# A state-space mixer with a feed-forward part: the feed-forward part cut into blocks and placed inside the last block's operand stage

### What does this kernel compute?

```python
x = x + mixer(layernorm(x))      # projections, convolution, a two-component recurrence over
                                 # 32 heads x 32 states along time, gate, output projection
x = x + ffn(layernorm(x))

def ffn(x, W1, b1, W2, b2, scale):          # W1 512 x 128, W2 128 x 512
    lt = x[:, 1:17]                         # 16 tokens of the normalised x
    even, odd = lt[:, ::2], lt[:, 1::2]
    m1 = outer products of the first 4 pairs,  as 512 x 128
    m2 = outer products of the last 4 pairs,   as 128 x 512
    h = gelu(x @ (W1 + scale * m1).T + b1)
    return h @ (W2 + scale * m2).T + b2
```

### What does the change do?

The feed-forward part goes by the eight blocks of 256 tokens (`u`). Statistics of blocks 0 to 5 are taken on ScalarE, each two blocks later, and their square roots and scales during the last recursion; block 6 and block 7 take theirs on VectorE. Outer products, transposes, hidden layer, Gelu and back projection of blocks 0 to 4 are placed between the `scale`, `chunk_inputs` and `scores` of the last block's operand stage, those of 5 and 6 between its last scores, that of 7 at the end. Residual and bias are now preloaded into PSUM by matmuls with the identity, and the result goes into `x1` by a copy. In the last block `mask_scores(b, 0)` stands behind the next three steps of `operands`, and the scores of the second half are masked in two parts.

```diff
-            residual_rows(NB - 1)
-            sp.wait_ge(w_mm, 16 * NB)
+            sp.wait_ge(w_mm, 16 * NB - 8 + max(LAST_USE[2:]))
             sp.dma_start(w1, a["w1"]).then_inc(ffn_w, 16)
             sp.dma_start(w2, a["w2"]).then_inc(ffn_w, 16)
             sp.dma_start(b2b, a["b2"].partition_broadcast(P)).then_inc(ffn_w, 16)
             sp.dma_start(b1, a["b1"]).then_inc(ffn_w, 16)
             sp.dma_start(scale, a["scale"].partition_broadcast(P)).then_inc(ffn_w, 16)
-            sp.wait_ge(ln2, 2 * EARLY + 3)
-            sp.dma_start(lt[0:1, :].rearrange("o (t d) -> o t d", d=DM), xn2[1:17, 0, :]).then_inc(lt_moved, 16)
+            sp.wait_ge(d_mm, 2 * NB)
+            sp.wait_ge(val_mm, NB)
+            sp.wait_ge(norm_act, 1)
+            for i in range(2):
+                sp.dma_start(lt[i][0:1, :].rearrange("o (t d) -> o t d", d=DM),
+                             xn2[1 + 8 * i:9 + 8 * i, 0, 0, :]).then_inc(lt_moved, 16)
+            residual_rows(NB - 1)
             yd = a["y"].rearrange("(i p) d -> p i d", p=P)
-            for f in range(FG):
-                sp.wait_ge(o_step, 2 * (f + 1))
-                sp.dma_start(yd[:, 4 * f:4 * f + 4, :], yout[:, 4 * f:4 * f + 4, :]).then_inc(stored, 16)
-            sp.wait_ge(stored, 16 * FG)
+            for u in range(NB):
+                sp.wait_ge(o_step, u + 1)
+                sp.dma_start(yd[:, 2 * u:2 * u + 2, :], x1[:, 2 * u:2 * u + 2, :]).then_inc(stored, 16)
+            sp.wait_ge(stored, 16 * NB)
...
-            def outputs_local(b):
-                pe.wait_ge(gm_ready, 3 * b + 3)
-                pe.wait_ge(sv_ready, 2 * b + 2)
-                for half in range(2):
-                    pe.matmul(ps[:, 5, TB * half:TB * half + TB], ident[:, :], SV[:, half, :], start=(half == 0), stop=False)
+            def outputs_local(b, halves=(0, 1)):
+                if 0 in halves:
+                    pe.wait_ge(sv_ready, 2 * b + 2)
+                    pe.wait_ge(gm_ready, 3 * b + 2)
+                    for half in range(2):
+                        pe.matmul(ps[:, 5, TB * half:TB * half + TB], ident[:, :], SV[:, half, :], start=(half == 0), stop=False)
+                if 1 in halves:
+                    pe.wait_ge(gm_ready, 3 * b + (3 if b + 1 < NB else 4))
                 for c in range(CH):
-                    for g in range(G):
-                        gc = g * CH + c
-                        mm = pe.matmul(out_rows(g, c), ub[:, gc, :], GM[gc // HG][:, gc % HG, :], start=False, stop=False)
-                mm.then_inc(local_mm, 1)
+                    for gh in halves:
+                        for g in range(4 * gh, 4 * gh + 4):
+                            gc = g * CH + c
+                            mm = pe.matmul(out_rows(g, c), ub[:, gc, :], GM[gh][:, gc % HG, :], start=False, stop=False)
+                if 1 in halves:
+                    mm.then_inc(local_mm, 1)
...
+            def outer_products():
+                def token(t):
+                    i = (t - 1) % 8
+                    return lt[(t - 1) // 8][0:1, DM * i:DM * i + DM]
+                pe.wait_ge(lt_moved, 32)
+                pe.wait_ge(raw_ready, 16 * NB)
+                for r in range(4):
+                    pe.matmul(ps[:, 7, DM * r:DM * r + DM], token(2 + 2 * r), token(1 + 2 * r), start=True, stop=True)
+                pe.wait_ge(gate_ready, NB)
+                for r in range(4):
+                    out = ps[:, 6, :].rearrange("p (q o) -> p q o", q=4)[:, :, 32 * r:32 * r + 32]
+                    mm = pe.matmul(out, token(10 + 2 * r), token(9 + 2 * r).rearrange("o (k q) -> o q k", q=4),
+                                   start=True, stop=True)
+                mm.then_inc(outer, 1)
+            def turn_tokens(u):
+                pe.wait_ge(x1_ready, NB if u + 1 < NB else NB + 1)
+                if u:
+                    pe.wait_ge(h_ready, 4 * u - 2)
+                if u < UA:
+                    pe.wait_ge(norm_act, 2 * u + 2)
+                else:
+                    pe.wait_ge(norm_dve, 2 * (u - UA) + 2)
+                for i in range(2):
+                    mm = pe.transpose(ps[:, 6 if u else 4, DM * i:DM * i + DM], xn2[:, u % 3, i, :], ident[:, :])
+                mm.then_inc(turned2, 1)
+            def hidden(u):
+                pe.wait_ge(copied2, u + 1)
+                if u == 0:
+                    pe.wait_ge(ffn_ready, 2)
+                for hb in range(4):
+                    if u:
+                        pe.wait_ge(h_ready, 4 * u - 2 + 2 * (hb // 2))
+                    pe.matmul(ps[:, 6 + hb // 2, TB * (hb % 2):TB * (hb % 2) + TB], w1[:, P * hb:P * hb + P],
+                              xn2T[:, TB * u:TB * u + TB], start=True, stop=True).then_inc(h_mm, 1)
+            def back(u):
+                if u == 0:
+                    pe.wait_ge(ffn_w, 80)
+                else:
+                    pe.wait_ge(o_step, u)
+                out = ps[:, 4, 0:TB]
+                pe.matmul(out, ident[:, :], x1_flat[:, TB * u:TB * u + TB], start=True, stop=False)
+                pe.matmul(out.rearrange("p (i d) -> p i d", d=DM), ident[:, :],
+                          b2b.unsqueeze(1).broadcast_to([P, 2, DM]), start=False, stop=False)
+                for hb in range(4):
+                    pe.wait_ge(h_ready, 4 * u + hb + 1)
+                    for i in range(2):
+                        mm = pe.matmul(out[:, DM * i:DM * i + DM], hT[:, u % 2, hb, P * i:P * i + P],
+                                       w2[:, hb, :], start=False, stop=(hb == 3 and i == 1))
+                mm.then_inc(o_mm, 1)
...
+            def last_half(b):
+                outer_products()
+                scale(b, 2)
+                turn_tokens(0)
+                scale(b, 3)
+                hidden(0)
+                turn_tokens(1)
+                back(0)
+                scale(b, 4)
+                hidden(1)
+                chunk_inputs(b, 0)
+                scale(b, 5)
+                inputs_moved(b, 0)
+                turn_tokens(2)
+                scores(b, 0, 0)
+                back(1)
+                scores(b, 0, 1)
+                scale(b, 6)
+                hidden(2)
+                turn_tokens(3)
+                back(2)
+                scale(b, 7)
+                scores(b, 0, 2)
+                hidden(3)
+                scores(b, 0, 3)
+                turn_tokens(4)
+                back(3)
+                hidden(4)
+                back(4)
+                chunk_inputs(b, 1)
+                turn_tokens(5)
+                inputs_moved(b, 1)
+                scores(b, 1, 0)
+                hidden(5)
+                scores(b, 1, 1)
+                back(5)
+                turn_tokens(6)
+                scores(b, 1, 2)
+                outputs_local(b, (0,))
+                hidden(6)
+                scores(b, 1, 3)
+                back(6)
+                outputs_local(b, (1,))
+                outputs_state(b, 0)
+                outputs_state(b, 4)
+                projection(b)
+                turn_tokens(NB - 1)
+                hidden(NB - 1)
+                back(NB - 1)
...
             def chunk_inputs(b, gh):
                 act.wait_ge(k_mm, 2 * b + gh + 1)
                 act.wait_ge(kin_mm, 2 * b + gh)
+                if b >= 2:
+                    act.wait_ge(ln_var, 2 * b - 2)
                 act.activation(kraw[:, :, :], ps[:, 5, :].rearrange("p (a m) -> p a m", m=4 * DH),
...
+            def token_stats(u):
+                act.wait_ge(x1_ready, u + 2)
+                for i in range(2):
+                    t = 2 * u + i
+                    act.activation(kraw[:, 4 * i:4 * i + 4, :].rearrange("p a m -> p (a m)"), x1[:, t, :], ACT.Identity,
+                                   scale=-1.0 / DM, accum_out=ln_mv[:, t, 0:1]).then_inc(ln_sum, 1)
+                for i in range(2):
+                    t = 2 * u + i
+                    act.wait_ge(ln_sum, t + 1)
+                    act.activation(kraw[:, 8 + 4 * i:12 + 4 * i, :].rearrange("p a m -> p (a m)"), x1[:, t, :], ACT.Square,
+                                   bias=ln_mv[:, t, 0:1], accum_out=ln_mv[:, t, 1:2]).then_inc(ln_var, 1)
+            def token_roots():
+                act.wait_ge(ln_var, 2 * UA)
+                act.activation(ln_rstd[:, 0:2 * UA], ln_mv[:, 0:2 * UA, 1], ACT.Sqrt, bias=ln_guard[:, :],
+                               scale=1.0 / DM).then_inc(root2, 1)
+            def normed(u, i0=0):
+                act.wait_ge(rstd_ready, 1)
+                if u == 0:
+                    act.wait_ge(w_mm, 16 * NB - 8 + max(LAST_USE[2:]))
+                elif u >= 3:
+                    act.wait_ge(lt_moved, 32)
+                    act.wait_ge(turned2, u - 2)
+                for i in range(i0, 2 if u or i0 else 1):
+                    t = 2 * u + i
+                    act.activation(xn2[:, u % 3, i, :], x1[:, t, :], ACT.Identity, bias=ln_off[:, t:t + 1],
```

(281 more changed lines are left out.)

20 lines of the change are left out of this document (5 added, 15 removed).

### Where does the old version spend its time?

One profiled execution on the slowest core, in us unless ns is written; L12 is line 12 of the kernel. 1 busy time (PEld: TensorE's weight loads), 2 busy tenths in 40 slices (PEclk: granted clock), 3 DMA queues, 4 the chain that ended last, 5 costly groups with the idle time before them and its releaser, 6 DMA issues.

```text
span 924.5 us, 37345 instructions
## 1 busy us (share of the span) xinstructions
PE 699.1 (76%) x16848; PEld 533.2 (58%) x16848; DVE 814.0 (88%) x1611; ACT 457.5 (49%) x629; POOL 440.4 (48%) x577
## 2 busy tenths in 40 slices
PE   3367877987798769877898779877987599735588
PEld 2255655655666656656576656666656467524556
DVE  5668988999999999988999999999999999998322
ACT  2165656536473638354653657274836384610142
POOL 3000143593448456644359444944574565654600
PEclk9998997999799989899799989997999899865679
DMA  5022301210022102110121002200211020010001
GB/s 207 0 71 86 111 1 49 79 49 30 23 79 73 33 2 99 51 49 7 49 78 50 30 26 76 75 31 11 91 51 54 2 84 14 3 32 4 4 2 46
DMA packets 19087, 44.20 MB, mean 48 GB/s; under 512 B 3072, under 2 KB 9360, under 8 KB 18800
## 3 DMA queue, kind: packets, MB, share of 16 engines
q1 hardware_dynamic: 18928, 41.82, 13.3%
HBM read 39.13 MB, written 2.49 MB: 45 GB/s over the span
## 4 chain that ended last, share of the span: by engine, by line
PE 39%; DVE 33%; issue 10%; ACT 6%; POOL 5%; DMA 0%; DVEq 0%; POOLq 0%; ACTq 0%
PE ps L444 15%; DVE ps L1220 7%; PE ps L544 6%; DVE rec_t L1178 5%; DVE ZS L1182 5%; DVE AB L1220 4%; PE ps L460 4%; POOL C L1011 3%; DVE E L1261 3%; DVE raw L1220 3%; PE ps L381 2%; DVE rt L1197 2%; POOL st_all L1053 2%; PE ps L749 2%; PE ps L738 1%
## 5 line engine op out<-in xcount | busy, mean ns | idle before, releaser
L444 PE MATMUL ps<-V,w_ring 128*128 128x256 f32 x1024 | 266.3, 409 | 35.9 <-ACT raw L835 20.4
L444 PEld LDWEIGHTS ps<-V,w_ring 128*128 128x128 f32 x1024 | 197.7, 202 | 80.8 <-issue 29.6
L1182 DVE TENSOR_TENSOR ZS<-ZS,rec_t 128x128 f32<-128x128 f32 x512 | 151.7, 334 | 0.0
L1178 DVE TENSOR_TENSOR rec_t<-AB,ZS 128x128 f32<-128x128 f32 x512 | 150.1, 331 | 0.3
L544 PE MATMUL ps<-C,raw 32*32 32x32 f32 x8192 | 100.6, 206 | 57.4 <-issue 42.2
L544 PEld LDWEIGHTS ps<-C,raw 32*32 32x32 f32 x8192 | 90.8, 118 | 80.1 <-issue 79.8
L825 ACT ACTIVATE sq<-ps 128x512 f32<-128x512 f32 x128 | 76.6, 600 | 102.0 <-PE ps L444 101.2
L1011 POOL TENSOR_TENSOR C<-AB,raw 128x1024 f32<-128x1024 f32 x32 | 75.5, 2386 | 71.0 <-DVE AB L1220 71.0
L891 ACT ACTIVATE vb<-hist 32x512 f32<-32x512 f32 x64 | 40.2, 628 | 108.7 <-PE ps L570 58.1
L1000 POOL TENSOR_TENSOR raw<-AB,E 128x1024 f32<-128x1024 f32 x16 | 38.1, 2382 | 111.5 <-DVE AB L1220 111.5
L1220 DVE TENSOR_TENSOR ps<-raw,ps 128x1024 f32<-128x1024 f32 x64 | 78.1, 1221 | 8.0 <-PE ps L480 7.3
(11 more groups left out here) (164 smaller groups left out, 1340.3 us busy)
## 6 DMA issues: line engine op xcount, KB each, us to landing
w_ring<-in_w_bc SPq DMA_DIRECT2D x64, 512.0 KB, 3.3
x_scratch<-raw SPq DMA_DIRECT2D x1, 1024.0 KB, 3.8
xt<-in_x SPq DMA_DIRECT2D x8, 128.0 KB, 2.1
out_y<-C SPq DMA_DIRECT2D x4, 256.0 KB, 2.2
x<-x_scratch SPq DMA_DIRECT2D x7, 128.0 KB, 3.4
coef<-in_sel SPq DMA_DIRECT2D x1, 512.0 KB, 4.3
w_conv<-in_conv_w SPq DMA_DIRECT2D x1, 512.0 KB, 4.6
w_ring<-in_w SPq DMA_DIRECT2D x2, 256.0 KB, 3.0
```

Source lines behind the costliest of these rows:

```text
L444: mm = pe.matmul(ps[:, 6 + u % 2, TB * i:TB * i + TB], weights[:, half, P * g4:P * g4 + P], V[:, half, :], start=(half == 0), stop=(half = ...
L1178: dve.tensor_tensor(rec_t[:, gh], m, two_ways(ZS, *src, r), ALU.mult).then_inc(rec_m, 1)
L1182: dve.tensor_tensor(two_ways(ZS, *new, r), two_ways(ZS, *old, r), rec_t[:, gh], op).then_inc(rec_a, 1)
```

### How long did it take before?

| | us |
|---|---|
| time, median of 3 runs (range) | 926.7 (926.04 to 927.7) |
| profiled execution, its own time | 926.33 |
| its span in the trace | 924.5 |
| VectorE busy | 814.0 (88%) |
| TensorE busy, matmuls | 699.1 (76%) |
| ScalarE busy | 457.5 (49%) |
| GpSimd busy | 440.4 (48%) |
| granted TensorE clock, mean share of full speed | 0.898 |

### What was predicted before the run?

The prediction took the serial tail of 34.9 us behind the last residual as the part to shorten: 926.7 - 28 gross gain + 16 costs = 914.7 us, range 903 to 922.

### What happened to the run time?

The edit saved 1.5% of the run time.

The changed kernel took 911.95 us in the median (911.34 to 916.99, 4 runs) against 927.2 us of the kernel before (926.04 to 929.03, 4 runs): ratio 0.9846, 95% interval 0.9807 to 0.9884. The forecast was 914.7 us, range 903 to 922. The profiled execution took 911.87 us, its span is 910.1 us.

A forecast was written before the change was run, and what follows sets the result against it.

The forecast's parts named there:

- The tail behind the last residual falls from 34.9 to 13 us: Behind the last residual only two token tiles stay, priced at about 13 us instead of 34.9, which removes 22 us.
- The low clock may double the last block's matmuls: In the tail, 2 us of hidden and 1.8 us of back matmuls at full clock take up to double at low clock.
- Nine us of stretch in the operand stage: Last block's operand stage: inserted matmuls make TensorE and ScalarE take turns, so scale, scores and chunk inputs wait; costs 9 us.
- Five us between the last scores, one less for issue gaps: Feed-forward work placed between the last scores costs 5 us there; issue gaps filled give back 1 us.
- The early transposes and outer products (6.1 us) leave the last stretch: Early transposes (3.2 us) and outer products (2.9 us) leave the last stretch, counted as gain.
- A stall of 3 us ahead of the stage: Last recursion: first tile's normalisation waits for VectorE, delays the second state spreading some 3 us and holds up the gating.
- The way to the other side, TensorE staying at the low clock: Inserted matmuls take twice their time, turn-taking hits the operand chain, 30 us given back: about 929 us; slower had chance 0.08.

### Why the forecast held, and where its terms were off

The kernel became 15 us faster, 911.95 against 927.2 us, because TensorE's feed-forward work was moved from a serial tail, which TensorE worked through nearly alone (busy 30.7 of 34.5 us), into stages where TensorE idled: the tail fell from 34.9 to 14.0 us. With blocks 0 to 6 run in one piece behind the last scores the kernel took 938.35 us, 1.1% more than before the change; so the place makes the gain, and the new form costs time.

Four stages are meant below: the operand stage, from VectorE's first operand step to ScalarE's last copy of chunk inputs (`kin`); from there to the last scores; from there to the last residual; and the tail behind it.

- *The tail behind the last residual falls from 34.9 to 13 us.* It fell to 14.0 us, a gain of 20.9 us against 22 forecast. The 3.7 us from the residual to the first hidden matmul came out as 3.8 us, though the pieces differ: before, that stretch held a table load of 1.28 us and a Gelu. Now the load for Gelu runs beside VectorE's normalisation, ahead of need, off the chain. The Trainium skill (ScalarE: Activation LUTs, What ACT_TABLE_LOAD costs) gives about 1283 ns for a load; the trace agrees, with 1283 ns for each.
- *The low clock may double the last block's matmuls.* The hidden layer did take 3.78 us at the end against 1.73 us in the operand stage; the clock granted was 0.50 from its start to the end of the preloads, after a stage in which TensorE was busy 9.0 of 14.8 us. The tail's sum also lists no preloads of residual and bias, and these took 0.85 us each. Which of the two makes the microsecond that the tail is longer than priced is not shown.
- *Nine us of stretch in the operand stage.* It was 7.1 us. With blocks 0 to 4 left out the stage is 5.0 us shorter, so 24 us of TensorE work cost 5.0 us; of the other 2.1 us the addition of the outer products to the weights on VectorE takes 1.2 us on the chain of waits (0.57 + 0.67 us). From the first scores to the last chunk inputs TensorE took 25.5 us with 2.3 us of gaps; moving the scale matmul for which VectorE waited 4.5 us ahead changed neither the time clearly (914.95 us, intervals overlapping) nor that stretch (25.2 us), so TensorE's stream as a whole sets it. The reason given was turn-taking of TensorE and ScalarE. The trace of the changed kernel has it in two places, in which TensorE stands 4.1 us in all:

```profile
820.86 1.28 ACT L998 ACT_TABLE_LOAD   x1
...
823.10 0.41 PE L626 MATMUL ps<-ident,w_ring 128*128 128x128 f32 x2 [2.34 <-issue]
...
843.27 0.41 PE L626 MATMUL ps<-ident,w_ring 128*128 128x128 f32 x2 [1.78 <-ACT w_ring L983]
```

By the program the transposes at 823.10 us wait for block 0's Gelu, which stands behind a table load of 1.28 us; those at 843.27 us wait for block 3's normalisation. How much of the stretch goes with these waits was not tried.
- *Five us between the last scores, one less for issue gaps.* It was 2.7 us. With blocks 5 and 6 behind the scores the kernel took 920.23 us: 3.2 us less ahead of the last scores, 9.0 us more behind them. Issue gaps, in which TensorE waits for nothing that the profile shows, came to 5.7 us there and to 2.5 us with the blocks between, so more than the one microsecond that was credited.
- *The early transposes and outer products (6.1 us) leave the last stretch.* They did, but the stage from the last scores to the last residual shrank by 2.2 us only. One back projection of 2.8 us (0.63 + 0.43 + 1.78) now stands in it, while 2.0 us of the outputs moved from it to the stage before. And the outer products' 2.9 us were no gain there: in the kernel before TensorE ran them while ScalarE made the last state spreading (the copies into `vb`, for which the next outputs wait), as its chain and ScalarE's timeline show:

```profile
881.74 1.08 PE ps L692 x8
882.82 1.82 PE ps L695 x8
```

```profile
881.83 2.58 ACT L891 ACTIVATE vb<-hist 32x512 f32<-32x512 f32 x4 [16.26 <-PE ps L570]
```

In the changed kernel TensorE waits for that spreading instead (waits of TensorE from the last `kin` to the last residual):

```profile
PE ps L584 <- ACT vb L950: 2.7, 1, 2.7
```

- *A stall of 3 us ahead of the stage.* It was forecast that the first tile's normalisation delays ScalarE's state spreading and with it the gating, a step of VectorE near the end of the last recursion. This step failed. VectorE waited 0.3 us before the gating. The rows of the last recursion, from the timeline of ScalarE and VectorE in the changed kernel:

```profile
797.54 0.17 DVE L1434 TENSOR_TENSOR ln_off<-ln_mv,ln_rstd 128x12 f32<-128x12 f32 x1
...
797.75 0.49 ACT L983 ACTIVATE w_ring<-xn_pad,ln_off,ln_rstd 128x128 f32<-128x128 f32 x1 [8.04 <-DVE ln_off L1434]
...
798.15 2.57 ACT L950 ACTIVATE vb<-hist 32x512 f32<-32x512 f32 x4
...
802.88 0.69 DVE L1417 TENSOR_TENSOR YG<-ps,GS 128x512 f32<-128x512 f32 x1 [0.32 <-issue]
```

The state spreading (`vb`) does wait behind the normalisation for VectorE's scales (`ln_off`), as said. But from its start to the gating takes 4.7 us here, while the kernel before had 7.1 us between the two (797.11 to 804.25 us): the delay was paid out of slack, 2.4 us of it. The forecast took a delay of one piece for a delay of the end without asking how long that piece had lain finished.
- *The way to the other side, TensorE staying at the low clock,* came about for the first of the blocks alone: block 0's hidden layer took 3.40 us and its back projection 2.87 us, at granted clocks of about 0.6, against 1.73 and 1.78 us later in the stage. The Trainium skill (TensorE: Matmul & The Clock Gate, What's actually happening) says that the throttled rate is the default and activity releases it. The trace agrees: the granted clock was 0.50 in the middle of the operand stage where TensorE was busy 6.15 of 15.3 us, 1.00 where the inserted work made that 23.0 of 26.3 us, and 0.50 again when the five blocks were left out.

That the sum came within 3 us of the measured time is in part luck, since terms too high and too low nearly cancelled: forecast were +9, +4, -6.1 and -22 us in the four stages and +3 us ahead of them, and the traces have +7.1, +2.7, -2.2, -20.9 and -1.1 us, the last within what runs differ by.

### What carries over to other kernels?

A serial tail that one engine works through alone is worth moving into an earlier stage where that engine idles, even in smaller and dearer pieces: here 24 us of matmuls cost 5 us in a stage that another engine set. Once the stream of the engine that takes the work runs nearly full, as it did here, the stream as a whole sets the end, and moving one late piece ahead brought nothing. Before a delayed piece is charged to the end, look how long its result lay unused in the trace. And before a piece is credited for leaving a stage, look what ran beside it: here the outer products' 2.9 us had covered a copy on ScalarE, and 2.7 us of waiting took their place.

### What did the runs show of the hardware?

TensorE paused 1.65 to 2.03 us at a time in a run of small score matmuls (32 columns, blocks 5 and 6 moved behind the scores) with no wait that the profile shows, and with feed-forward matmuls of 128 and 256 columns between the scores the pauses came to 2.5 us instead of 5.7 us. Each of those three pauses begins 0.2 to 0.8 us behind a packet of 16 KB of the DMA queue that the profile names instruction (868.3, 871.6 and 878.7 us); behind a fourth packet, at 874.9 us, matmuls of 256 columns run on without a pause. Fetching instructions is thus a candidate for the cause; no run tests it.
